# Feed-forward sum in two PSUM banks, with residual and statistics by halves

**Profile.** One profiled execution on the slowest core, in us unless ns is written; L12 is line 12 of the kernel. 1 busy time (PEld: TensorE's weight loads), 2 busy tenths in 40 slices (PEclk: granted clock), 3 DMA queues, 4 the chain that ended last, 5 costly groups with the idle time before them and its releaser, 6 DMA issues.

```text
span 1535.4 us, 27205 instructions
## 1 busy us (share of the span) xinstructions
PE 1396.1 (91%) x10501; PEld 953.1 (62%) x10541; DVE 1105.6 (72%) x3074; ACT 692.0 (45%) x1295; POOL 398.3 (26%) x586
## 2 busy tenths in 40 slices
PE   3499999999899998999988999999989999889998
PEld 2266667566665666666665666666666666666665
DVE  2766876768666696667966687777876779666785
ACT  3134554345434454336534365434543455433652
POOL 2031430224211251203502044021421125120340
PEclk9699999999999999999999999999999999999999
DMA  7000000000000000000000000000000000000000
GB/s 209 8 1 1 2 8 8 1 1 2 8 8 0 1 2 8 8 1 1 2 7 8 1 1 1 15 1 1 1 8 8 1 1 1 8 8 1 1 1 8
DMA packets 21425, 13.97 MB, mean 9 GB/s; under 512 B 8080, under 2 KB 20160, under 8 KB 21296
## 3 DMA queue, kind: packets, MB, share of 16 engines
q1 hardware_dynamic: 17136, 7.30, 1.9%
q10 hardware_dynamic: 3664, 3.55, 0.8%
q0 software_dynamic: 496, 1.37, 0.3%
HBM read 10.11 MB, written 2.10 MB: 8 GB/s over the span
## 4 chain that ended last, share of the span: by engine, by line
PE 78%; DVE 13%; ACT 3%; issue 2%; DMA 0%; POOL 0%; SPq 0%; DVEq 0%; POOLq 0%
PE PS L769 10%; PE PS L580 9%; PE PS L848 7%; PE PS L582 7%; PE PS L581 7%; PE PS L843 6%; PE PS L899 4%; PE PS L542 3%; PE PS L878 3%; PE PS L760 2%; PE PS L888 2%; PE PS L634 2%; PE PS L827 2%; PE PS L607 2%; PE PS L835 1%
## 5 line engine op out<-in xcount | busy, mean ns | idle before, releaser
L769 PE MATMUL PS<-wdT,region 128*128 128x128 f32 x1152 | 163.7, 286 | 12.0 <-DVE region L1447 9.0
L769 PEld LDWEIGHTS PS<-wdT,region 128*128 128x128 f32 x1152 | 138.7, 191 | 48.6 <-DVE region L1447 20.6
L1042 ACT ACTIVATE region<-PS 128x512 f32<-128x512 f32 x144 | 86.1, 598 | 140.0 <-PE PS L582 139.8
L848 PEld LDWEIGHTS PS<-Wst,region 128*64 128x64 f32 x1792 | 95.5, 136 | 84.9 <-issue 42.5
L1447 DVE TENSOR_TENSOR region<-region,PS 128x512 f32<-128x512 f32 x128 | 87.9, 687 | 63.2 <-PE PS L760 63.2
L848 PE MATMUL PS<-Wst,region 128*64 128x128 f32 x1792 | 122.6, 279 | 0.0
L1078 ACT ACTIVATE region<-PS 128x512 f32<-128x512 f32 x128 | 76.4, 597 | 100.5 <-PE PS L848 100.4
L1439 DVE TENSOR_TENSOR region<-region,PS 128x512 f32<-128x512 f32 x144 | 97.9, 680 | 28.3 <-ACT region L1042 27.0
L1610 POOL TENSOR_TENSOR region<-region,s 128x512 f32<-128x512 f32 x64 | 66.7, 1043 | 197.2 <-DVE s L1514 197.2
L1476 DVE TENSOR_REDUCE var<-region 128x8 f32<-128x512 f32 x128 | 86.9, 679 | 42.0 <-ACT region L1078 42.0
L843 PE MATMUL PS<-Est,sum 128*128 128x512 f32 x224 | 115.0, 595 | 0.0
(11 more groups left out here) (309 smaller groups left out, 3353.1 us busy)
## 6 DMA issues: line engine op xcount, KB each, us to landing
x<-L_attn_a_x SPq DMA_DIRECT2D x16, 128.0 KB, 2.8
out<-region SPq DMA_DIRECT2D x16, 128.0 KB, 2.5
region<-L_attn_b_wq ACTq DMA_DIRECT2D x1, 512.0 KB, 5.1
region<-L_ffn_Wg SPq DMA_DIRECT2D x1, 512.0 KB, 5.7
region<-L_ffn_Wu SPq DMA_DIRECT2D x1, 512.0 KB, 14.8
region<-L_attn_b_wk ACTq DMA_DIRECT2D x1, 512.0 KB, 7.7
region<-L_ffn_Wd SPq DMA_DIRECT2D x1, 512.0 KB, 21.5
region<-L_attn_b_wv ACTq DMA_DIRECT2D x1, 512.0 KB, 10.4
```

Of the source, the lines that this page charges most:

```text
L769: last = pe.matmul(PS[:, 0, c * P:(c + 1) * P], hid[k][:, c * P:(c + 1) * P], wdT[:, order[k], :], start=(k == 0 and c == 0), stop=(k == B ...
L848: last = pe.matmul(o[b * CHUNK:(b + 1) * CHUNK, h * P:(h + 1) * P], xT[:, hp, a:a + CHUNK], Wst[:, b, hp, :], start=False, stop=True, skip ...
L1042: act.activation(sg[k % 3], PS[:, 2 + k % 2, :], ACT.Silu).then_inc(S["sg_ready"], 1)
```

**Timings so far.**

| what | value |
|---|---|
| the profiled execution's own time | 1537.28 us |
| its span | 1535.4 us |
| granted clock, mean | 0.972 |
| PE busy | 1396.1 us (91%) |
| DVE busy | 1105.6 us (72%) |
| ACT busy | 692.0 us (45%) |
| POOL busy | 398.3 us (26%) |
| chain that ended last, by engine | PE 78%, DVE 13%, ACT 3%, issue 2% |
| down products (line 769) | 1152 records, 163.7 us busy, 10% of the chain |
| statistics (line 1191) | 84 records, 19.5 us busy |

**Task.**

```python
x = x + attention(_layernorm(x), ...)      # A: windowed attention
x = x + ffn_ref(_layernorm(x), ...)        # B
x = x + ttt(_layernorm(x), ...)            # C: a scan over chunks of 64 tokens
x = x + ffn_ref(_layernorm(x), ...)        # D: the same weights as B

# ffn_ref(x)
cw  = top-4 routing weights of 16 experts, from sigmoid(x @ gate_w.T)
hg  = einsum('nh,eih->nei', x, Wg)
hu  = einsum('nh,eih->nei', x, Wu)
y   = einsum('nei,ne,ehi->nh', silu(hg) * hu, cw, Wd)
y   = y + silu(x @ Ws_g.T) * (x @ Ws_u.T) @ Ws_d.T
return x + y                               # x is here the normed input
```

**Patch.** The sum over the blocks is kept in two banks, 0 for chunks 0 and 1 and 1 for chunks 2 and 3, each with its own signal behind the last block. VectorE adds each half when its signal is there; in layer B it takes the statistics of chunks 0 and 1 between the two additions, and the layer norm of C then takes only those of chunks 2 and 3. The transposed gate weights, which were in bank 1, go to bank 6, one of the two banks of the replicated gates.

```diff
-        "y_ps": 2, "cw_ready": 2, "cwT_ps": 2, "cwT_ready": 2,
+        "y_ps": 4, "cw_ready": 2, "cwT_ps": 2, "cwT_ready": 2,
...
                     for c in range(CHUNKS):
-                        last = pe.matmul(PS[:, 0, c * P:(c + 1) * P], hid[k][:, c * P:(c + 1) * P], wdT[:, order[k], :],
-                                         start=(k == 0 and c == 0), stop=(k == BLOCKS - 1), skip_group_check=True)
-                    if k == BLOCKS - 1:
-                        last.then_inc(S["y_ps"], 1)
+                        last = pe.matmul(PS[:, c // 2, c % 2 * P:(c % 2 + 1) * P], hid[k][:, c * P:(c + 1) * P], wdT[:, order[k], :],
+                                         start=(k == 0 and c % 2 == 0), stop=(k == BLOCKS - 1), skip_group_check=True)
+                        if k == BLOCKS - 1 and c % 2:
+                            last.then_inc(S["y_ps"], 1)
...
-                cps = PS[:, 1, 0:256].bitcast(bf16)
+                cps = PS[:, 6, 0:256].bitcast(bf16)
...
-                        act.activation(cwT[0:3 * E, :], PS[:, 1, 0:256].bitcast(bf16)[0:3 * E, :], ACT.Copy).then_inc(S["cwT_ready"], 1)
+                        act.activation(cwT[0:3 * E, :], PS[:, 6, 0:256].bitcast(bf16)[0:3 * E, :], ACT.Copy).then_inc(S["cwT_ready"], 1)
...
-                statistics(chunks, 2 if l == 1 else 0)
+                statistics(chunks, 2 if l in (1, 2) else 0)
...
-                dve.wait_ge(S["y_ps"], at("y_ps", f + 1))
                 dve.wait_ge(S["xb_ready"], at("xb_ready", f + 2))
 
                 y = xb if f == len(ffn_no) - 1 else x.rearrange("p c n -> p (c n)")
-                dve.tensor_tensor(y, xb, PS[:, 0, :], ALU.add).then_inc(S["x_new"], 1)
+                for k in range(2):
+                    cols = slice(2 * k * P, (2 * k + 2) * P)
+                    dve.wait_ge(S["y_ps"], at("y_ps", 2 * f + k + 1))
+                    new = dve.tensor_tensor(y[:, cols], xb[:, cols], PS[:, k, 0:2 * P], ALU.add)
+                    if not k and f < len(ffn_no) - 1:
+                        need(mark(new))
+                        for c in range(2):
+                            dve.bn_stats(st6[:, c, :], x[:, c, :])
+                new.then_inc(S["x_new"], 1)
```

**Effect.** Run time went up by 1.3%.

The changed kernel takes 1550.4 us (median of four runs, 1550.13 to 1551.18) against 1531.91 us of the kernel before (four runs, 1524.48 to 1535.84, taken beside it): a ratio of 1.0133 with a 95% interval of 1.0089 to 1.0177 (the two medians alone give 1.0121). It is slower by 1.3% where 0.3% faster was forecast. The profiled execution of the kernel before, at 1537.28 us, is above all four of its timed ones, so the two profiles differ by 14 us where the medians differ by 18.5.

The account below looks back on a forecast made before the run. At the feed-forward layers' ends TensorE, VectorE and TensorE again were taken to bound the time by turns. Savings of 2.7 and 2.2 us made 4.9 of 1529.56, taken as 4: likeliest 1525.5 us, between 1517 and 1534.

Parts of the forecast that it names:

- Saving at the end of layer B: End of the first feed-forward layer, 8 times: splitting addition and statistics cuts 1.62 us to 1.28, saving 0.34, 2.7 in all.
- Saving at the end of layer D: End of the last feed-forward layer, 8 times: the addition shrinks from 0.69 to 0.42 us, saving about 0.27, 2.2 in all.
- The gates' transposes in another bank move nothing: Gates' transposes: the other bank costs nothing, as TensorE waits for their copy before the first replication in either case.
- The strongest other side: Down products alternating between two banks run some 20 ns longer, 576 times, 11.5 us, ending at 1537; slower by over 1% 0.04.
- In all 4.9 us ... I take 4 us: Whole kernel: both layers' savings make 4.9 us of 1529.56; some is swallowed by a later wait, so 4 us is taken.
- The range, 1517 to 1534 us: Whole kernel's time: range mostly the 11 us spread of three runs of before, more than the gain; within 1% 0.93.

**Why the prediction was wrong.**

The main cause of the slower time is TensorE's granted clock, which the edit lowered by its timing and not by adding work. The mean clock fell from 0.972 to 0.957. By (1 - clock) x span that is 43.0 and 66.6 us of full clock lost, 23.6 us more, part of it off the path; the span grew by 14.0 us, and 2.2 us of local gain lie under it. The kernel works through 8 turns, one per pair of sequences. The changed kernel has two low stretches of 6.8 us (TensorE at 1.2 instead of 2.4 GHz) in each turn from the second on, the profiled run of the kernel before one of 3.4 us in its last turns, and a turn takes 184.3 instead of 180.9 us. Single executions follow the clock too: of 14 more of the kernel before, two took 1524.7 and 1524.9 us at a mean clock of 0.983, seven 1528.7 to 1529.7 at 0.979 and one 1537.3 at 0.972; the four of the changed kernel took 1550.1 to 1551.2 at 0.957 to 0.958. Four experiments bear this out. With 0.39 us of useless statistics more per turn the changed kernel fell from 1550.4 to 1534.07 us, its mean clock at 0.970 to 0.981. With one statistic less, and nothing of the edit, the kernel before took 1551.6 to 1552.3 us three times and 1523.3 once. With TensorE's two idle stretches filled, so that the clock stays up, the kernels took 1515.29 us with the edit and 1518.68 without.

Point by point:

- *Saving at the end of layer B, forecast 0.34 us per turn.* Measured 0.19 (3.61 to 3.42 us from the last gate multiplication to the aggregation of the statistics). The order of the steps was right. The mis-sized term is how much earlier the first half of the sum is ready: taken as half of 1.00 us, it was the difference of VectorE's waits, 1.29 - 0.92 = 0.37 us. The 1.00 us came from halving a chain piece of 2.00 us for the 16 records of two blocks; 12 records take 1.55 us, so half a block is 0.45. And the first addition starts 0.09 us behind its last product, where 0.02 was assumed.
- *Saving at the end of layer D, forecast 0.27 us.* Measured 0.10 (3.02 to 2.92 us from the last gate multiplication to the first key scaling). The addition did end 0.26 us earlier. The next user of VectorE, the key scalings, was named rightly, but with the addition shorter they wait for TensorE's key products (line 595, to 256.33), which had been ready 0.1 us before they were needed.
- *The gates' transposes in another bank move nothing.* Nothing in the runs speaks against it: at equal clock the turns differ by 0.27 us, about the 0.29 of the two local gains.
- *The strongest other side: alternating banks make each down product 20 ns longer, 1537 us.* It did not happen; both kernels show 286 ns over 1152 records. The kernel did become slower by over 1%, to which a chance of 0.04 was given, but by another mechanism and by more.
- *"In all 4.9 us ... I take 4 us."* This is the step that failed. It carries the local gains to the end of the kernel, lets everything behind them run as fast as before, and has no term for the granted clock. The work of TensorE stayed the same, but its mean clock fell from 0.972 to 0.957 and the span grew by 14.0 us. With TensorE's idle stretches filled the edit saved 3.4 us, near the 4 forecast; that is in part luck, as the two gains it was added up from measure 0.19 and 0.10 us and not 0.34 and 0.27.
- *The range, 1517 to 1534 us, as the spread of the runs of before.* The 11 us were taken for noise around one time. The times of this kernel follow its mean clock (0.983 at 1524.7 us to 0.972 at 1537.3), as they would if it left the low clock sooner or later: its profiled turns go from 184.6 to 180.9 us. The turns of its other executions are not known. A kernel whose turns stay at 184.3 us lies outside the range, at 1550 us, and repeats within 1.1 us.

The Trainium skill, page "TensorE: Matmul & The Clock Gate", section "Part 1: The HAM clock gate", has the monitor that sets this clock run freely, not restarted by the kernel, so that the moment of a change depends on where the work falls against it. This case agrees: at the end of layer C the clock fell 184.32 us apart in both kernels, though a turn took 184.55 us in one and 184.25 in the other, and one and the same kernel, with one statistic less, ran at 1523.29 and at 1552.04 us. The same section puts the cost of the ramp, for modelling, at under 1% of a typical kernel's span. Here the clock falls anew in every turn of the changed kernel, and the executions of the kernel with one statistic less lie 1.9% apart.

Open is what makes a low stretch 3.4 or 6.8 us long, and what in an execution decides whether its turns settle at 184.3 or at 180.9 us. A single delay at the start, with the turns left as they are, was not tried. That it is the shorter turn, 0.29 us less, and not some other property of the edit that keeps the changed kernel at the low clock is borne out by the two kernels that change the turn's length alone, one by 0.39 us more and one by 0.19 us less; it is not shown for every execution, as one of the four executions with a statistic less took 1523.3 us.

**What to carry to other kernels.**

In a kernel of many like turns with idle stretches of TensorE of about 2 us, look at the granted clock in stretches of 20 us or less before adding up gains; the mean by slice hides 1%. A wide spread of repeated times can be a sign of such regimes (here 1524.5 to 1537.3 us), and a gain of a few tenths of a microsecond per turn can move the kernel wholly into one of them. Fill such idle stretches with products that nobody reads first (here 1.0% for the edited kernel against the kernel before, and 2.3% against itself), and judge small edits only then.

**What was not expected of the hardware.**

The clock fell to half although TensorE was idle for only 1.9 or 2.1 us, and the same idle time cost nothing, 3.4 us or 6.8 us of low clock, by its timing. Seventeen more products per turn made the kernel before 10.9 us faster (1529.56 to 1518.68). Removing a 0.2 us instruction from each turn made it some 22 us slower in three executions of four. At the end of layer C the distance between the clock's falls was 184.32 us in two kernels with different turns.
